# One list per expert for the routed rows, with TensorE products in the wait for them

### What does this kernel compute?

```
logits = tokens @ wg ; gates = softmax(logits)
idx1 = argmax(gates) ; idx2 = argmax of the rest        # "first" and "second" choice of a token
loc1 = cumsum(mask1) - mask1                            # place of a token among its expert's firsts
loc2 = cumsum(mask2) - mask2 + sum(mask1)               # seconds stand behind all firsts
keep1 = loc1 < C ; keep2 = loc2 < C
disp[idx1*C + loc1] += token*keep1 ; disp[idx2*C + loc2] += token*keep2
h = gelu(disp @ w_gate) ; eo = h @ w_down               # per expert
out = g1*keep1 * eo[f1] + g2*keep2 * eo[f2]
x = x + gb * out
```

### What does the change do?

There is one table, `line`, with a list of 512 rows for each expert and a tail where dropped rows go. Firsts fill an expert's list from the front, seconds from the back (`CAP - 1 - place`). Nothing is moved between lists, so SP's register loads, `append` and `moved` are gone, and SP loads rows as soon as both kinds of scatter have landed.

A second that was placed in an early block can later turn out to have no room, because more firsts came; the later first then overwrites it. For that, POOL waits before the scatters of a block until the seconds of the blocks before have landed, and `positions` now counts each expert's firsts for every block (five more products of 128 x 16 in blocks 0 to 2; the last block had them), and `route_c` multiplies, sums and compares them too.

On TensorE the 18 products become 20 that wait for the seconds' landing, 24 that wait for the firsts' landing, and 6 between the second transpose and the first `expert_up`.

```
-        line1 = nc.dram_tensor("line1", (E2 * LINE1, ROW), F32).ap()
-        line2 = nc.dram_tensor("line2", (E2 * LINE2, ROW), F32).ap()
+        line = nc.dram_tensor("line", (LINE, ROW), F32).ap()
...
-            def append(e):
-                sp.dma_start(line1[bass.ds(first[e] + e * LINE1, CAP), :],
-                             line2[e * LINE2:e * LINE2 + CAP, :]).then_inc(moved[e], 16)
-
-            sp.wait_ge(count_ready, 1)
-            first = [sp.value_load(count_i[0:1, e:e + 1], min_val=0, max_val=CAP) for e in range(E2)]
-            sp.wait_ge(scattered[1], 16 * TILES)
-            append(0)
-            append(1)
-            sp.wait_ge(scattered[0], 16 * TILES)
+            for k in range(2):
+                sp.wait_ge(scattered[k], 16 * TILES)
             for e in range(E2):
-                sp.wait_ge(moved[e], 16)
-                if 1 <= e < E2 - 1:
-                    append(e + 1)
                 if e >= 2:
                     sp.wait_ge(rowsT_ps, e - 1)
                     sp.wait_ge(back_i_ready, e - 1)
-                sp.dma_start(rows(e), line1[e * LINE1:e * LINE1 + CAP, :].rearrange("(t p) d -> p t d", p=P)) \
+                sp.dma_start(rows(e), line[e * CAP:(e + 1) * CAP, :].rearrange("(t p) d -> p t d", p=P)) \
                     .then_inc(rows_in[e], 16)
...
             def scatters(blk):
                 pool.wait_ge(dest_ready, blk + 1)
+                if blk >= 1:
+                    pool.wait_ge(scattered[1], 16 * BT * blk)
...
+                firsts = ps[:, B_D, None, BT * 2 * E2:BT * 2 * E2 + E2].broadcast_to([P, BT, E2])
                 for k in range(2):
-                    step(v.tensor_tensor(rt[:, k], pp[:, :, k * E2:(k + 1) * E2], o[:, :, k * E2:(k + 1) * E2],
-                                         ALU.mult))
-                after()
-                for k in range(2):
-                    step(v.tensor_reduce(tiles(loc, blk)[:, :, k], rt[:, k], AX.X, ALU.add))
-                after()
-
-                step(v.tensor_scalar(past[:], tiles(loc, blk)[:, :, 0], float(CAP), float(CAP), ALU.is_ge, ALU.mult))
-                step(v.tensor_tensor(tiles(dest, blk), tiles(loc, blk), tiles(exps, blk), ALU.add))
-                after()
-                first = tiles(dest, blk)[:, :, 0]
-                step(v.tensor_tensor(first, first, past[:], ALU.add))
+                    step(v.tensor_tensor(rt[:, k], pp[:, k], o[:, k], ALU.mult))
+                step(v.tensor_tensor(rt[:, 2], firsts, o[:, 1], ALU.mult))
+                if blk == LAST:
+                    step(v.tensor_scalar(count[:], firsts[:, 0], float(CAP), None, ALU.min))
+                after()
+                step(v.tensor_reduce(loc[:], rt[:, 0:3], AX.X, ALU.add))
+                after()
+
+                slot, base = (ap[:].rearrange("p (b t) k -> p b k t", t=BT)[:, blk] for ap in (dest, exps))
+                step(v.tensor_tensor(past[:, 1, :], loc[:, 1, :], loc[:, 2, :], ALU.add))
+                v.tensor_scalar(past[:, 0, :], loc[:, 0, :], float(CAP), float(SLOTS), ALU.is_ge, ALU.mult)
+                v.tensor_tensor(slot[:, 0], base[:, 0], loc[:, 0, :], ALU.add)
+                v.tensor_tensor(slot[:, 1], base[:, 1], loc[:, 1, :], ALU.subtract)
+                after()
+                step(v.tensor_scalar(past[:, 1, :], past[:, 1, :], float(CAP), float(SLOTS), ALU.is_ge, ALU.mult))
+                after()
+                step(v.tensor_tensor(slot, slot, past[:], ALU.add))
                 after()
                 v.tensor_copy(tiles(dest_i, blk), tiles(dest, blk)).then_inc(dest_ready, 1)
...
-            pe.wait_ge(moved[0], 16)
-            warm(18)
+            pe.wait_ge(scattered[1], 16 * TILES)
+            warm(20)
+            pe.wait_ge(scattered[0], 16 * TILES)
+            warm(24)
             rows_transpose(0)
             rows_transpose(1)
+            warm(6)
             expert_up(0)
```

More of the change, by code:

```diff
@@ L52 @@
 ROW = D + 3
-LINE1 = TOKENS + CAP
-LINE2 = TOKENS
+LINE = 2 * SLOTS + TOKENS
 LN_EPS = 1e-5
@@ L155, in block_kernel @@
         exps = sb("exps", [P, TILES, 2])
-        loc = sb("loc", [P, TILES, 2])
+        loc = sb("loc", [P, 3, BT])
         dest = sb("dest", [P, TILES, 2])
-        past = sb("past", [P, BT])
+        past = sb("past", [P, 2, BT])
         dest_i = sb("dest_i", [P, TILES, 2], U32)
         count = sb("count", [P, E2])
-        count_i = sb("count_i", [P, E2], U32)
         second = sb("second", [P, E2, BT])
@@ L203, in block_kernel @@
                              "onehot_ready", "pos_ps", "dest_ready"))
-        count_ready, scattered = sem("count_ready"), [sem(f"scattered_{k}") for k in range(2)]
-        moved = [sem(f"moved_{e}") for e in range(E2)]
+        scattered = [sem(f"scattered_{k}") for k in range(2)]
         rows_in = [sem(f"rows_in_{e}") for e in range(E2)]
@@ L294, in _ @@
             for e in range(E2):
-                sp.dma_start(line2[e * LINE2:e * LINE2 + CAP, :].rearrange("(p r) d -> p (r d)", p=P),
+                sp.dma_start(line[e * CAP:(e + 1) * CAP, :].rearrange("(p r) d -> p (r d)", p=P),
                              zero[:, 0:BT * ROW]).then_inc(zeroed, 16)
@@ L398, in scatter @@
             def scatter(k, t):
-                g.indirect_dma_start(out=(line1, line2)[k],
+                g.indirect_dma_start(out=line,
                                      out_offset=bass.IndirectOffsetOnAxis(dest_i[:, t, k:k + 1], 0),
@@ L1017, in route_b @@
                 step(v.tensor_tensor(rs[:, 8, :], rs[:, 7, :], rs[:, 3, :], ALU.subtract))
-                for k, rsrc, length in ((0, 4, LINE1), (1, 6, LINE2)):
-                    v.tensor_scalar(tiles(exps, blk)[:, :, k], rs[:, rsrc, :], -float(length), float(E2 * length),
+                for k, rsrc, base in ((0, 4, E2 * CAP), (1, 6, E2 * CAP + CAP - 1)):
+                    v.tensor_scalar(tiles(exps, blk)[:, :, k], rs[:, rsrc, :], -float(CAP), float(base),
                                     ALU.mult, ALU.add)
@@ L1028, in route_c @@
                 dve.wait_ge(pos_ps, blk + 1)
-                o = tiles(oh, blk)
-                pp = ps[:, B_D, 0:BT * 2 * E2].rearrange("p (t e) -> p t e", t=BT)
+                o = tiles(oh, blk).rearrange("p t (k e) -> p k t e", k=2)
+                pp = ps[:, B_D, 0:BT * 2 * E2].rearrange("p (t k e) -> p k t e", t=BT, k=2)
+                firsts = ps[:, B_D, None, BT * 2 * E2:BT * 2 * E2 + E2].broadcast_to([P, BT, E2])
                 for k in range(2):
-                    step(v.tensor_tensor(rt[:, k], pp[:, :, k * E2:(k + 1) * E2], o[:, :, k * E2:(k + 1) * E2],
-                                         ALU.mult))
+                    step(v.tensor_tensor(rt[:, k], pp[:, k], o[:, k], ALU.mult))
@@ L1041, in route_c @@
                 after()
-                first = tiles(dest, blk)[:, :, 0]
-                step(v.tensor_tensor(first, first, past[:], ALU.add))
+                step(v.tensor_scalar(past[:, 1, :], past[:, 1, :], float(CAP), float(SLOTS), ALU.is_ge, ALU.mult))
+                after()
+                step(v.tensor_tensor(slot, slot, past[:], ALU.add))
                 after()
                 v.tensor_copy(tiles(dest_i, blk), tiles(dest, blk)).then_inc(dest_ready, 1)
-            def counts():
-                dve.wait_ge(pos_ps, NBLK)
-                step(v.tensor_scalar(count[:], ps[:, B_D, BT * 2 * E2:BT * 2 * E2 + E2], float(CAP), None, ALU.min))
-                after()
-                v.tensor_copy(count_i[:], count[:]).then_inc(count_ready, 1)
@@ L1150, in _ @@
             route_c(LAST)
-            counts()
             slot_kinds()
@@ L1351, in positions @@
                     last = mm(o, ones, before[:, blk, :], start=False)
[L1352 to L1356, removed]
+                o = ps[:, B_D, BT * 2 * E2:(BT + 1) * 2 * E2]
+                for t in range(BT * blk, BT * blk + BT):
+                    mm(o, ones, ohb[:, t, :], start=(t == BT * blk), stop=False)
+                last = mm(o, ones, before[:, blk, :], start=False)
                 last.then_inc(pos_ps, 1)
```

### What does the profiler show before the change?

The page is one execution under the profiler, slowest core; times in us unless marked ns, Lnnn a source line. Parts: engine busy times, 40 slices in busy tenths (PEclk is TensorE's granted clock), DMA queues, the critical chain, the costliest instruction groups (busy, mean ns, idle before and its releaser), DMA issues.

```text
span 372.5 us, 4896 instructions
## 1 busy us (share of the span) xinstructions
PE 275.3 (74%) x1586; PEld 214.7 (58%) x1586; DVE 233.6 (63%) x694; ACT 148.1 (40%) x278; POOL 127.1 (34%) x149
## 2 busy tenths in 40 slices
PE   1847557849599899998999899994303899999400
PEld 1423233426567577776887798884202589989400
DVE  2469999969869879598577726749450432342116
ACT  3650452447724457153463636450200454351100
POOL 3101270264100230313020472153748116466733
PEclk9996976976899999999999999999555599999955
DMA  7993003000200000000000010000104634211175
GB/s 221 405 387 161 1 1 114 0 0 0 91 24 2 0 1 3 1 2 0 2 0 1 2 52 7 4 29 31 43 30 131 172 96 129 66 35 44 55 198 147
DMA packets 18312, 25.01 MB, mean 67 GB/s; under 512 B 2032, under 2 KB 14448, under 8 KB 17520
## 3 DMA queue, kind: packets, MB, share of 16 engines
q1 hardware_dynamic: 16240, 20.46, 16.9%
q0 software_dynamic: 2048, 4.25, 3.4%
HBM read 15.16 MB, written 11.68 MB: 72 GB/s over the span
## 4 chain that ended last, share of the span: by engine, by line
PE 50%; DVE 26%; issue 7%; ACT 6%; DMA 5%; POOL 4%; SPq 1%; DVEq 0%; ACTq 0%; POOLq 0%
PE ps L1202 46%; DVE nd L850 3%; DVE qp L838 3%; DVE kv L829 2%; PE ps L1223 2%; POOL line L399 2%; DVE acc L927 2%; DMA wmod_sb<-in_wmod 1%; ACT hid L579 1%; DMA wide<-chosen 1%; DVE st L715 1%; DMA phi<-line 1%; PE ps L1466 1%; POOL rstd L365 1%; DVE phi L811 1%
## 5 line engine op out<-in xcount | busy, mean ns | idle before, releaser
L1202 PE MATMUL ps<-w_sb,hid 128*128 128x128 f32 x512 | 59.9, 276 | 0.7 <-DVE acc L927 0.7
L1202 PEld LDWEIGHTS ps<-w_sb,hid 128*128 128x128 f32 x512 | 58.7, 192 | 1.9 <-DVE acc L927 0.9
L579 ACT ACTIVATE hid<-ps,s_sb 128x512 f32<-128x512 f32 x64 | 43.1, 684 | 27.7 <-PE ps L1202 26.9
L1202 PE MATMUL ps<-kv,c_sb 128*128 128x512 f32 (+1 forms) x96 | 41.7, 547 | 6.0 <-DVE qp L838 5.0
L399 POOL DMA_INDIRECT line<-h3r,dest_i x32 | 31.3, 978 | 23.3 <-DVE dest_i L1045 14.6
L1202 PE MATMUL ps<-h2h,w1h 128*128 128x512 f32 x80 | 37.1, 463 | 0.5 <-ACT hid L579 0.3
L1202 PE MATMUL ps<-h2l,w1h 128*128 128x512 f32 x80 | 32.4, 405 | 0.0
L1202 PE MATMUL ps<-h2h,w1l 128*128 128x512 f32 x80 | 32.2, 403 | 0.0
L1202 PEld LDWEIGHTS ps<-wd_sb,hid 128*128 128x128 f32 x256 | 29.7, 192 | 0.8 <-ACT hid L270 0.2
L1202 PE MATMUL ps<-wd_sb,hid 128*128 128x128 f32 x256 | 30.0, 275 | 0.0
L1202 PEld LDWEIGHTS ps<-kv,c_sb 128*128 128x128 f32 x96 | 18.3, 213 | 18.7 <-issue 17.0
(11 more groups left out here) (199 smaller groups left out, 530.7 us busy)
## 6 DMA issues: line engine op xcount, KB each, us to landing
line<-wuh SPq DMA_DIRECT2D x8, 262.0 KB, 13.3
line<-line SPq DMA_DIRECT2D x8, 262.0 KB, 3.2
phi<-line SPq DMA_DIRECT2D x8, 262.0 KB, 3.1
wd_sb<-in_w_down SPq DMA_DIRECT2D x1, 2048.0 KB, 12.3
chosen<-wuh SPq DMA_DIRECT2D x4, 512.0 KB, 11.3
wst<-in_w_up SPq DMA_DIRECT2D x2, 1024.0 KB, 5.6
wide<-chosen SPq DMA_DIRECT2D x8, 256.0 KB, 4.6
x_sb<-in_x SPq DMA_DIRECT2D x4, 256.0 KB, 6.9
```

Of the source, the lines that this page charges most:

```text
L579: a_.activation(hid[:, e % 2, u % FC, :], ps[:, B_UP[u % 2], :], ACT.Silu, bias=s_sb[:, c:c + 1]).then_inc(hid_ready, 1)
L1202: return m.matmul(o, l, r, start=start, stop=stop)
```

### How fast was the old version?

| | |
|---|---|
| median of 3 runs | 373.05 us (373.0 to 373.94) |
| the profiled execution's own time | 374.51 us |
| its span, first to last instruction | 372.5 us |
| PE busy | 275.3 us, 74% |
| DVE busy | 233.6 us, 63% |
| ACT busy | 148.1 us, 40% |
| POOL busy | 127.1 us, 34% |
| mean granted TensorE clock | 0.881 |

### Faster or slower?

The kernel now needs 0.64% less time.

The changed kernel takes 371.44 us (median of 20 runs, 370.11 to 373.04), the kernel before 373.62 us (20 runs beside them, 371.43 to 375.24): ratio 0.9936, interval 0.9919 to 0.9954. It is faster by more than the 0.3% that a measurement can tell. A second series of 12 runs gave 371.61 us and 0.994 (0.992 to 0.996). The profiled execution took 370.89 us.

A forecast was written before the change was run, and what follows sets the result against it. It took the passage from routing to the experts, at TensorE's half-rate clock, as the bound. Passage -3.4 and routing +1.1 gave -2.3; 373.05 - 2.3 + 0.7 = 371.45, rounded to 371.5 us, range 370.2 to 373.4.

The forecast's parts named there:

- The products: TensorE before the first transposes: 20 products at the low clock, then 24 mostly at the full one, costing 0.1 us.
- The term for the passage: From routing to the experts: third expert's transposes at 294.4 instead of 297.90, 3.5 us less 0.1, so 3.4 us gained.
- The moves: On SP's queue: dropping them leaves the first rows' load unchanged but lands the second rows at 290.0 instead of 291.91.
- the price alone, 0.7 us: Before the first expert_up: early second rows by themselves gain only 0.7 us, since the first rows' low part is needed.
- The routing: route_c: 0.33 us more per block, 0.43 in the last; passed on in blocks 0 and 1; 1.1 us later in all.
- the cover in block 2: After block 2's route_c, DVE waits 0.33 us for POOL's rstd, so the added routing passes nothing on there.
- The correction of 0.7 us: Added to the forecast: half of 1.4 us that shorter runs of the kernel before might already save by an earlier clock.
- rival 1: The clock rises late, in the second group of products: 371.5 to 373.8 us, middle 372.6; chance 0.2.
- Case 1: The same as rival 1: a late clock rise at TensorE's second group, at worst 1.1 us gained; chance 0.2.
- Case 2: Before the transposes, products on constants do not raise the clock and stand in the way: 376.7 us; chance 0.08.
- Case 3: The clock falls back in the wait for the rows before expert_up, costing 2.3 us: 373.8 us; chance 0.06.
- Case 4: The routing costs its upper bound, 2.4 us: 372.8 us; chance 0.06.

The follow-up runs named there:

- lists_only: The change without any of its three groups of products on constants: 374.19 us, ratio 1.001 to the kernel before.
- products_only: The kernel before, keeping its two lists and moves, with the change's groups of 20, 24 and 6 products: 373.68 us, ratio 0.9985.
- routing_only: The kernel before with only the routing's additions, its addresses, moves and 18 products unaltered: 374.26 us, ratio 1.0011.
- moves_behind: The kernel before with products of 20, 24 and 6, and each rows' load issued ahead of the next move: 371.64 us, ratio 0.9937.
- no_first20: The change without its first group of 20 products: 373.67 us, ratio 0.9988 to the kernel before.
- no_six: The change without the six products between the second transposes and the first expert_up: 371.94 us, ratio 0.994 to the kernel before.
- before_again: The kernel before once more, unaltered, for a second profiled execution: 373.77 us, ratio 0.9996.
- no_cast: The change with the last sum of the addresses written straight into dest_i as integers: 372.17 us, ratio 0.9952 to the kernel before.
- lists_lean: The change with addresses written straight as integers and 24 products instead of 20 in the first group: 371.95 us, ratio 0.9946 to the kernel before.
- change_again: The changed kernel once more, unaltered: 371.61 us, ratio 0.994 to the kernel before.
- moves_lean: The kernel before with each move behind the rows' load, products 24, 24 and 6, and addresses written straight as integers: 370.61 us, ratio 0.991.

### Why was the prediction right?

**The products.** The term for the passage, 3.4 us, measured 3.48; it holds the early second rows too. The steps came in place: 24 products in 2.88 us (0.120 each, where the ratio of `expert_up` gave 0.124), the first `expert_up` at 291.56 (291.5 said), the third expert's transposes at 294.47 (294.4 said).

**The moves.** That they do not hold the first load was right, and so was the price alone, 0.7 us: `lists_only` gained 0.83. What the prediction did not price is the products without the early rows. In the profiles products alone took 0.23 us off B and lists alone 0.83, both together 3.48; neither gives the rest, 2.4 us, without the other. The prediction had written that late second rows would "show in full". They do: at the full clock nothing hides them, and `products_only` stands 1.71 us longer for them than the change. In that profile the clock fell on top of it, for another 1.2 us.

**The routing.** 1.1 us said, 1.01 measured: block 0's `route_c` is 0.31 us longer and the last one's 0.38. From block 0's `route_c` to block 1's it takes 0.30 us more and from there to block 2's 0.31, but from block 2's to the last one's only 0.02: the cover in block 2 held. TensorE's wait in block 0 grew by 0.17 beside the 0.13 us that the five more products (209.42 to 209.55) took out of it. `routing_only` shows 0.95 with nothing else changed, and without POOL's new wait, which therefore costs nothing that can be seen. It pays for the one list, and `moves_behind` shows that the passage hardly needs that: its B is only 0.25 us above the change's.

**The correction of 0.7 us** found no support, though the total held. It supposed that the shorter runs of before had the clock raised earlier. The second profile of before has the same late rise, and its span is 0.7 us shorter since routing began 1.0 us earlier (210.40 against 211.39), with 0.3 us more behind B. Measured against 20 runs of before, the change is worth 2.2 us, close to the sum of 2.3 without the correction; the three runs shown had a median 0.57 us below that of the 20. The forecast was 1.55 us below the median that it started from, and the measured gain is 2.18. The correction and the low median cancel, so it is luck that 371.5 lies within 0.1 us of the measured time. That the terms of the passage and of the routing came out is not. An early rise does occur in the old arrangement, in `routing_only`'s profile. How often it does in the kernel before, two profiles can't say. Of the 97 runs beside the experiments the four shortest, 371.89 to 372.19 us, have mean granted clocks of 0.891 to 0.897 against 0.882 for all, which would fit, but no trace shows where their clock was higher.

**The range.** Its ends do not come out of their own words: the full 3.5 us with the least routing and half of the 0.7 give 370.5 and not 370.2, and the far end of rival 1 was 373.8 and not 373.4. The measured time lies well inside either way.

**The rivals.** Case 1, a late rise, appeared in neither profile of the change; `no_first20` has it by construction. The rule named for it (the Trainium skill, "TensorE: Matmul & The Clock Gate", Part 1: the same kernel is released after different numbers of matmuls in different runs) agrees with the same 18 products in `routing_only`, where the clock rose during the transposes at 289.31, and in the kernel before, where it had not risen by 290.54; these are two kernels, but alike in this passage. Case 2 is refuted, since products on constants do raise the clock. Case 3 is what `products_only` does, and the change avoids it. The Trainium skill's same page says in Part 4 that transposes do not count as busy the same way. Whether transposes alone would lose the clock, no run separates: it fell with transposes behind a wait of 1.87 us, and held with transposes between waits of 0.26 and 0.57 us (`no_six`) and around one of 1.45 us (`routing_only`). Case 4 lies 1.4 us above the cost measured.

### What carries over to other kernels?

Work that only raises the clock pays if what follows arrives before the clock falls again, so its price is worked out together with the next wait behind it. Look first for the cheap edit that makes the late operand early: here two lines moved on SP's queue gave the time of a new data layout, without its cost in the routing. Split the trace at a point that lies as far ahead as the edits allow, and compare the time around the span as well, since here two executions of one kernel began the changed part 1 us apart, and kernels differed by up to 0.35 us outside the span.

### What did the runs show of the hardware?

- The same 18 products at the low clock were followed by a rise at about 290 in one execution (`routing_only`) and by none until past 296 in two others (before, `before_again`), with the same waits around them. What decides it stays open.
- The clock fell behind a wait of 1.87 us in which TensorE did nothing, after 2.79 us of products and 0.66 us of transposes at the full rate (`products_only`). It did not fall over a wait of 1.45 us between two groups of transposes (`routing_only`).
- The time around the profiled span was steady within a kernel and differed between kernels: 1.78 to 1.86 us in the 20 runs of the change, 1.97 to 2.09 in 97 runs of before, 2.12 to 2.26 in those of `no_cast` and `lists_lean`. Why is not shown.
- The end of the kernel varies with nothing changed there: POOL's wait for the first load of `chosen`, behind the last expert, was 5.29 us in `change_again`, 5.60 in `lists_lean` and 5.91 in `moves_lean`. The next two rows are of `change_again` and of `moves_lean`.

```profile
355.88 1.26 POOL L432 TENSOR_TENSOR wide<-wide 128x512 f32<-128x512 f32 x1 [5.29 <-DMA wide<-chosen]
```

```profile
356.79 1.26 POOL L445 TENSOR_TENSOR wide<-wide 128x512 f32<-128x512 f32 x1 [5.91 <-DMA wide<-chosen]
```
